# Feed-forward weight sums moved from the context stage to the self-attention heads, and first cross-attention loads reordered

## The chip, the cores and the metric

The kernel runs on one core of one Trainium2 chip. The metric is the device time of one launch in microseconds (us), less is better. The core has a matrix engine (TensorE, PE in the profile, with its weight loads as PEld), a vector engine (VectorE, DVE), an activation engine (ScalarE, ACT), a general engine (GpSimd, POOL) and a queue engine (SyncE, SP) that here only issues DMAs. ACT and POOL issue DMAs too, each on a queue of its own.

## What is computed

One decoder layer on x of 2 x 512 x 512: causal self-attention with 16 heads in 4 groups, cross-attention of 16 heads over a context of 2 x 1024 x 512 with an additive mask and int8 projections, and a feed-forward block whose weights are rounded to -1, 0 and 1. Cut to what matters here:

```python
x = x + attn(layernorm(x))            # q, k with biases and positions, softmax, @ wo
# cross-attention
q = w8a8_linear(layernorm(x), wq, bq) # rows and weights rounded to int8
k = ctx @ wk.T + bk
v = ctx @ wv.T + bv
scores = einsum('bhnd,bhld->bhnl', q, k) / sqrt(32) + mask
x = x + w8a8_linear(softmax(scores) @ v, wo, bo)
# feed-forward
def weight_quant(w):                  # one scale for a whole matrix
    s = 1.0 / clip(mean(abs(w)), 1e-5)
    return clip(round(w * s), -1, 1) / s
h = silu(bit_linear(y, w_gate)) * bit_linear(y, w_up)
x = x + bit_linear(rms_norm(h), w_down)
```

Each scale needs the sum of absolute values of a matrix of 2048 x 512 (w_gate, w_up) or 512 x 2048 (w_down), 12.58 MB in all. The change is about where these sums are taken, and about the first loads of the cross-attention.

## The kernel before

The program is a chain of stages. Each is a block in which the five engines run their own instruction lists, joined by semaphores, and each block ends with a barrier of all engines. What an engine does in a block is done in the order of its list, so a wait holds back all that stands behind it there.

- **Context stage** (`context_block`). `turns` lists the work of PE: transposes of key weights and context rows, 16 key turns ("k": 12 matmuls each, three passes over hi and lo halves), 4 transposes of value weights, then 16 value turns ("v", 12 matmuls each). PE has six banks (NB), so a turn may start when the turn six places back is freed. ACT writes the high half of a key turn (L310), DVE the low half (L347), both into a double buffer `kst`, from which SP stores 2 x 256 KB (L209) into `keys_split`; ACT waits for the store of two keys before. DVE takes value turns out (L325) into the double buffer `vst`, stored by SP (L221, 256 KB); DVE waits for the store of two values before. Among the stores SP issues loads: context rows, value weights, x (2 MB, after key 11), and four pieces of wkv.
- In the same stage POOL loads 24 pieces of 512 KB of the feed-forward weights (L240) into six pieces of `ctx_rows`, which is free once the context is transposed. ACT takes the sum of absolute values of each with one instruction (L288, 128x1024), one after each key turn and up to two in each value turn.
- **Projection stage** (`self_attention_block`): x is normalised, transposed and multiplied into values, and int8 weights of the cross-attention are made.
- **Heads stage** (`heads_block`): a software pipeline. `Plan` cuts the work of one of 4 groups into PER = 32 slots, 4 for each of 8 heads. In slot x PE makes the scores of item x, transposes item x-4 and multiplies item x-9 with values; ACT does `round_pt` (L820), `exponentials` (L810), `round_qk` (L804), `round_out` (L828) and weight splits; DVE does the masked maximum, the low halves and the output sums. Slots -10 to 21 are written out, 22 to 53 are a loop over the groups and then once more written out. `pipe.due(g, x, start)` says for which group a step with that start is due in slot x. An item m = 0..3 of a head has 512, 384, 256 or 128 columns.
- **Cross-queries stage** (`cross_queries_block`): SP loads int8 weights, `packed_k0` (4 x 512 KB) and mask half 0 (1 MB), and then stores eight queries as DVE finishes them (`queries_split`, 2 x 256 KB each), the first four from `xprobsT`, the last four from `late_queries`. Last in the stage it issues mask half 1 (1 MB) and `quad_v0` (512 KB). ACT, after the fourth query, waits for the store of the first and issues the load of `packed_q0` (4 x 256 KB); the last four queries' high halves stand behind it.
- **Cross-attention stage** (`cross_attention_block`): units of 8 items of 128 x 1024 scores; units 0 and 1 use `packed_q0`, `packed_k0`, `quad_v0`, units 2 and 3 the buffers with number 1. DVE adds the mask and takes the maximum (L1578), ACT the exponentials (L1501), PE scores (L1420), transposes (L1433) and products with values (L1449). SP waits first for the stores of all eight queries (`t0.stored`, four semaphores of two queries each), then loads `packed_q1` (4 x 256 KB), `packed_k1` (4 x 512 KB), `quad_v1` and the output weights, then waits for progress of unit 1 to load the next group. POOL rounds the feed-forward weights; it waits for both mask halves first.
- **Tail** (`tail_block`): output projection of the second batch and the feed-forward block.

## Time and profile before

| | us |
|---|---|
| three timed runs | 994.12, 997.13, 997.15 |
| their median | 997.13 |
| the profiled execution | 1001.24 |
| its span | 999.2 |
| context stage, to the first matmul of the next | 0 to 129.05 |
| heads stage | 165 to 548 |
| cross-queries stage | 548.3 to 579.2 |
| cross-attention stage, from | 579.2 |
| TensorE busy | 915.4 (92%) |
| ACT busy | 588.4 (59%) |
| DMA, whole span | 116.36 MB |

The page gives busy times of each engine over the span, and over 40 slices of 25 us. TensorE is the busiest by far, but its share is a mean over stages: it is lowest in the slices of the context stage, around 165 us, around 560 us and in the tail. So the reading goes by stage, with the view of stretches (busy time, granted TensorE clock as a share of full speed, DMA share and rate), then the timeline of an engine in a stretch, which gives for each instruction how long its engine sat idle before it and what ended that.

### The profile page before, as it was taken

The numbers are of one execution on the slowest core, as the hardware profiler recorded it, in microseconds if no ns is written. First come the engines' busy times: TensorE is split into PE (matmuls) and PEld (weight loads), VectorE is DVE, ScalarE is ACT, GpSimd is POOL, SyncE is SP. The second block draws the span as 40 slices with busy tenths as digits, with TensorE's granted clock in tenths as the row PEclk, the third lists the DMA queues.
The fourth block names the chain that finished last, engine by engine and source line by source line (L and its number), as shares of the span: only waits on it lengthen the run. The fifth ranks groups of instructions, "written<-read, shape, count | busy, mean of one in ns | idle before, by whom it ended". The sixth has DMA issues, their size and how long they took to land. (4 is left out here: it accounts for less than half of the span.)

```text
span 999.2 us, 17051 instructions
## 1 busy us (share of the span) xinstructions
PE 915.4 (92%) x5614; PEld 672.2 (67%) x5614; DVE 710.3 (71%) x1607; ACT 588.4 (59%) x1192; POOL 310.2 (31%) x224
## 2 busy tenths in 40 slices
PE   6989777899999999999987678999999999988898
PEld 5867665688888888888866445666666666643444
DVE  3422674689768776877665776888888889757894
ACT  3336341556546554645541666878887888677774
POOL 0023000000000000000000246888978889427740
PEclk9999798999999999999999769999999999989999
DMA  5798761101100100100000999688587741077001
GB/s 177 263 389 314 234 184 53 43 1 54 43 1 23 50 22 0 52 31 0 1 11 0 243 295 240 159 213 189 194 216 190 197 138 55 1 151 145 1 15 71
DMA packets 94292, 116.36 MB, mean 116 GB/s; under 512 B 32672, under 2 KB 61984, under 8 KB 94112
## 3 DMA queue, kind: packets, MB, share of 16 engines
q1 hardware_dynamic: 84640, 82.67, 30.9%
q0 software_dynamic: 9024, 31.99, 9.9%
q10 hardware_dynamic: 576, 1.05, 0.4%
q8 instruction: 28, 0.46, 0.2%
q14 instruction: 24, 0.20, 0.1%
HBM read 83.18 MB, written 26.21 MB: 109 GB/s over the span
## 5 line engine op out<-in xcount | busy, mean ns | idle before, releaser
L1578 DVE CUSTOM_DVE_ANT_0 xprobs<-xscore,mask_half 128x1024 f32<-128x1024 f32 x128 | 155.2, 1215 | 4.8 <-PE xscore L1420 4.6
L1501 ACT ACTIVATE xprobs<-xprobs,xneg_max 128x1024 f32<-128x1024 f32 x128 | 146.3, 1143 | 2.6 <-DVE xneg_max L1578 2.5
L1155 POOL TENSOR_SCALAR norm<-norm,row_inv_scale 128x512 f32<-128x512 f32 x8 | 5.4, 692 | 457.2 <-DVE row_inv_scale L1202 457.2
L1433 PE MATMUL xtrans<-identity,xprobs 128*128 128x128 f32 x1024 | 135.5, 275 | 3.0 <-ACT xprobs L1501 1.2
L1433 PEld LDWEIGHTS xtrans<-identity,xprobs 128*128 128x128 f32 x1024 | 118.9, 142 | 24.9 <-ACT xprobs L1501 7.5
L820 ACT ACTIVATE probsT_hi<-trans_bank 128x128 fp32r<-128x128 f32 (+3 forms) x128 | 55.2, 431 | 117.9 <-PE trans_bank L738 72.9
L1589 DVE COPY xprobsT<-xtrans 128x512 f32<-128x512 f32 x128 | 88.4, 690 | 45.0 <-issue 22.9
L1512 ACT ACTIVATE xprobsT<-xtrans 128x512 f32<-128x512 f32 x128 | 76.4, 597 | 61.3 <-PE xtrans L1433 59.8
L1420 PE MATMUL xscore<-packed_k,packed_q 128*128 128x512 f32 x256 | 98.5, 470 | 11.2 <-PEq L1054 6.4
L810 ACT ACTIVATE probs<-probs,neg_max 128x512 f32<-128x512 f32 (+3 forms) x128 | 71.9, 561 | 44.2 <-DVE neg_max L907 41.3
L1372 POOL TENSOR_SCALAR ffn_weight_rows<-ffn_weight_rows 128x1024 f32<-128x1024 f32 x24 | 87.4, 3642 | 2.2
L1420 PEld LDWEIGHTS xscore<-packed_k,packed_q 128*128 128x128 f32 x256 | 40.7, 199 | 66.0 <-issue 57.2
L1449 PE MATMUL xout_bank<-xprobsT,quad_v 128*32 128x256 f32 x1024 | 82.2, 393 | 0.9 <-DVE xprobsT L1589 0.9
L1375 POOL TENSOR_SCALAR ffn_weight_ternary<-ffn_weight_rows 128x1024 bf16<-128x1024 f32 x24 | 66.6, 2774 | 29.1 <-DMA ternary_wg<-ffn_weight_ternary 14.7
L86 PE MATMUL proj_bank<-normT_hi,qk_weights_hi 128*128 128x512 f32 x160 | 64.8, 405 | 5.9 <-DVE qk_weights_lo L866 5.9
L913 DVE RECIPROCAL inv_denominator<-denominator 128x1 f32<-128x1 f32 x128 | 20.4, 159 | 69.7 <-PE score_bank L88 59.8
L926 DVE TENSOR_TENSOR probsT_lo<-trans_bank,probsT_hi 128x128 fp32r<-128x128 f32 (+3 forms) x128 | 62.2, 486 | 10.4 <-ACT probsT_hi L820 8.8
L87 PE MATMUL proj_bank<-normT_lo,qk_weights_hi 128*128 128x512 f32 x160 | 64.1, 400 | 0.0
L88 PE MATMUL proj_bank<-normT_hi,qk_weights_lo 128*128 128x512 f32 x160 | 64.0, 400 | 0.0
L907 DVE CUSTOM_DVE_ANT_0 probs<-score_bank,causal 128x512 f32<-128x512 f32 (+3 forms) x128 | 60.6, 473 | 3.4 <-PE score_bank L88 3.1
L738 PE MATMUL trans_bank<-identity,probs 128*128 128x128 f32 x320 | 55.9, 273 | 0.7 <-DVE probsT_lo L926 0.6
L86 PE MATMUL proj_bank<-o_weights_hi,attn_outT_hi 128*128 128x512 f32 x128 | 51.1, 399 | 4.8 <-DVE x L946 3.3
(250 smaller groups left out, 2157.8 us busy)
## 6 DMA issues: line engine op xcount, KB each, us to landing
packed_k<-keys_split SPq DMA_DIRECT2D x32, 512.0 KB, 13.9
packed_q<-queries_split SPq DMA_DIRECT2D x28, 256.0 KB, 7.0
keys_split<-key_hi SPq DMA_DIRECT2D x16, 256.0 KB, 4.6
keys_split<-key_lo SPq DMA_DIRECT2D x16, 256.0 KB, 6.0
ctx_rows<-in_wg POOLq DMA_DIRECT2D x8, 512.0 KB, 9.1
ctx_rows<-in_wu POOLq DMA_DIRECT2D x8, 512.0 KB, 7.6
values_scratch<-value_out SPq DMA_DIRECT2D x16, 256.0 KB, 2.3
ctx_rows<-in_wd POOLq DMA_DIRECT2D x8, 512.0 KB, 7.5
```

Of the source, the lines that this page charges most:

```text
L86: nc.tensor.matmul(out, stat_hi, mov_hi, start=start, stop=False)
L87: nc.tensor.matmul(out, stat_hi, mov_lo, start=False, stop=False)
L810: nc.scalar.activation(sl, sl, ACT.Exp, bias=nmax[:, h % 2, i:i + 1], scale=-1.0, accum_out=den[:, h % 2, i:i + 1]).then_inc(s["exp_done"], 1)
L1372: chain.link(nc.gpsimd.tensor_scalar(w, w, -ROUND, 1.0, ALU.add, ALU.min))
L1375: chain.link(nc.gpsimd.tensor_scalar(wtern[:, :], w, -1.0, None, ALU.max))
L1420: last = nc.tensor.matmul(p_s[i % 2][:, n * 512:n * 512 + 512], qp[qq][:, h, q0:q0 + P], kp[qq][:, h, n * 512:n * 512 + 512], start=True, ...
L1433: last = nc.tensor.transpose(p_t[hp][:, h2, t * P:t * P + P], S[u % 2][:, (2 * hp + h2) * HT + t, lb * P:lb * P + P], k.ident[:, :])
L1449: last = nc.tensor.matmul(p_o[u % 2][32 * h:32 * h + 32, 0, :], vp[qq][:, lb, 32 * h:32 * h + 32], PT[:, lb % 4, h, :], start=lb == 0, sto ...
L1501: nc.scalar.activation(sl, sl, ACT.Exp, bias=nmax[:, u % 2, i:i + 1], scale=-1.0, accum_out=den[:, u % 2, i:i + 1]).then_inc(s["exp"], 1)
L1512: nc.scalar.activation(PT[:, lb % 4, 0:2, :], p_t[0][:, :, :], ACT.Copy).then_inc(s["ev_a"], 1)
L1578: nc.vector.tensor_tensor_reduce(S[u % 2][:, i, :], p_s[i % 2][:, :], mask[UNITS[u][1]][:, i % HT, :], -1.0, BIG, ALU.add, ALU.min, nmax[: ...
L1589: nc.vector.tensor_copy(PT[:, lb % 4, 2:4, :], p_t[1][:, :, :]).then_inc(s["ev_v"], 1)
```

## The change

1. The sums of the feed-forward weights leave the context stage. They are taken in the heads stage instead: 12 in each of the 4 groups, 48 pieces of 128x512 (256 KB), all through one buffer `ffn_chunk`. POOL issues each load when ACT has done the sum before. ACT takes a sum at the end of the slots in `SUM_AT`; DVE adds a group's twelve parts to a total once a group.
2. In the cross-queries stage `quad_v0` is loaded right behind `packed_k0`, ahead of mask half 0. Mask half 1 is issued by ACT at the start of the cross-attention stage.
3. The queries' stores get a semaphore each for the first four, and two for the last four. In the cross-attention stage SP waits only for the queries 2 and 3 before it loads `packed_q1`, `packed_k1` and `quad_v1`; it waits for all stores after that. The output weights are loaded behind the whole next group.

```diff
@@ context_block @@
-        SPARE = 6
-        SUMMED = {**{turn: 1 for turn in turns[at[("cT", LC - 1, KC - 1)] + 1:] if turn[0] == "k"},
-                  **{("v", lt, 0): 2 for lt in range(LT)}}
...
-            pool.wait_ge(s_pe, at[("cT", LC - 1, KC - 1)] + 1)
-            for n in range(FFN_PIECES):
-                if n >= SPARE:
-                    pool.wait_ge(s_sum, n - SPARE + 1)
-                pool.dma_start(spare[n % SPARE], ffn_chunk(io, n)).then_inc(s_chunk[n % SPARE], 16)
...
-                sums((what, a, kc))
-            act.wait_ge(s_sum, FFN_PIECES)
@@ heads_block @@
+    SUM_AT = [0, 3, 5, 8, 11, 13, 16, 19, 21, 24, 27, 29]
+    NSUM = len(SUM_AT)
+    chunk = k.sb("ffn_chunk", [P, 512], F32, c)
+    total, parts = k.asum[:, 0:NSUM], k.asum[:, NSUM:2 * NSUM]
...
+    @block.gpsimd
+    def _(pool):
+        for n in range(G * NSUM):
+            if n:
+                pool.wait_ge(s_sum, n)
+            pool.dma_start(chunk[:, :], sum_chunk(n)).then_inc(s_chunk, 16)
...
+        def absolute_sum(turn, n):
+            if n == 0:
+                act.wait_ge(s_total, count(turn, 1, 1))
+            act.wait_ge(s_chunk, count(turn, NSUM * 16, (n + 1) * 16))
+            nc.scalar.activation(chunk[:, :], chunk[:, :], ACT.Abs, accum_out=parts[:, n:n + 1]).then_inc(s_sum, 1)
...
+            for n, x0 in enumerate(SUM_AT):
+                if turn := pipe.due(g, x, x0):
+                    absolute_sum(turn, n)
...
+            if turn := pipe.due(g, x, SUM_AT[-1] + 1):
+                dve.wait_ge(s_sum, count(turn, NSUM, NSUM))
+                dve.wait_ge(s_total, count(turn, 1, 1))
+                nc.vector.tensor_tensor(total, total, parts, ALU.add).then_inc(s_total, 1)
@@ AttentionLoads @@
-        self.stored = [k.sem(f"xq_stored{i}") for i in range(4)]
-        self.all_stored = B * KC // 4 * 2 * 16
+        self.stored = [k.sem(f"xq_stored{i}") for i in range(KC + 2)]
+        self.all_stored = [32] * KC + [64] * 2
@@ cross_queries_block, SP @@
             t0.load_keys(sp, 0, 0)
+            t0.load_values(sp, 0, 0)
             t0.load_mask(sp, 0, 0)
...
-            t0.load_mask(sp, 0, 1)
-            t0.load_values(sp, 0, 0)
@@ cross_attention_block, SP @@
-            for stored in t0.stored:
-                sp.wait_ge(stored, t0.all_stored)
-
+            for i in (2, 3):
+                sp.wait_ge(t0.stored[i], t0.all_stored[i])
             t0.load_queries(sp, 0, 1)
             t0.load_keys(sp, 0, 1)
             t0.load_values(sp, 0, 1)
-            sp.dma_start(k.woT, w8[1]).then_inc(k.s_out_in, 16)
+            for stored, n in zip(t0.stored, t0.all_stored):
+                sp.wait_ge(stored, n)
             for it in range(1, GROUPS):
                 load(it)
+                if it == 1:
+                    sp.dma_start(k.woT, w8[1]).then_inc(k.s_out_in, 16)
@@ cross_attention_block, ACT @@
+            t0.load_mask(act, 0, 1)
             pipe.slots(act, slot)
```

How the order moves. First ACT at the start of the heads stage, before; `probs` are the exponentials, `probsT_hi` the rounded transposes, `group_v_hi` the values' high half:

```order
L810 ACTIVATE probs,denominator<-probs,neg_max 128x512 [waits h_scores_read]
L810 ACTIVATE probs,denominator<-probs,neg_max 128x384 [waits h_scores_read]
L804 ACTIVATE queriesT_hi<-biased_qk 128x512 [waits h_pos_added]
L810 ACTIVATE probs,denominator<-probs,neg_max 128x256 [waits h_scores_read]
L781 ACTIVATE qk_weights_hi<-weights_in 128x512 [waits h_in_w4]
L810 ACTIVATE probs,denominator<-probs,neg_max 128x128 [waits h_scores_read]
L793 ACTIVATE group_v_hi<-v_all 128x512
L820 ACTIVATE probsT_hi<-trans_bank 128x128 [waits h_trans_done]
```

And after:

```order
L805 ACTIVATE probs,denominator<-probs,neg_max 128x512 [waits h_scores_read]
L829 ACTIVATE ffn_chunk,ffn_abs_sums<-ffn_chunk 128x512 [waits h_chunk_in,h_sums_added]
L805 ACTIVATE probs,denominator<-probs,neg_max 128x384 [waits h_scores_read]
L799 ACTIVATE queriesT_hi<-biased_qk 128x512 [waits h_pos_added]
L805 ACTIVATE probs,denominator<-probs,neg_max 128x256 [waits h_scores_read]
L776 ACTIVATE qk_weights_hi<-weights_in 128x512 [waits h_in_w4]
L805 ACTIVATE probs,denominator<-probs,neg_max 128x128 [waits h_scores_read]
L788 ACTIVATE group_v_hi<-v_all 128x512
L829 ACTIVATE ffn_chunk,ffn_abs_sums<-ffn_chunk 128x512 [waits h_chunk_in]
L815 ACTIVATE probsT_hi<-trans_bank 128x128 [waits h_trans_done]
```

A sum stands behind the exponentials of slot 0 and another behind slot 3; each waits for its piece of weights.

Next SP in the cross-queries stage, before; the numbers at the names are those of the buffers:

```order
L1096 DMA q_weight_intT<-int8_weightsT 128x2048
L1036 DMA packed_k0<-keys_split 32x4x1024 x4
L1045 DMA mask_half0<-in_mask 128x2x1024
L1103 DMA queries_split<-xprobsT 128x512 [waits xq_lo]
L1103 DMA queries_split<-xprobsT 128x512
```

And after:

```order
L1106 DMA q_weight_intT<-int8_weightsT 128x2048
L1046 DMA packed_k0<-keys_split 32x4x1024 x4
L1051 DMA quad_v0<-values_scratch 128x8x128
L1055 DMA mask_half0<-in_mask 128x2x1024
L1114 DMA queries_split<-xprobsT 128x512 [waits xq_lo]
L1114 DMA queries_split<-xprobsT 128x512
```

The values now stand ahead of mask half 0 and of all stores of queries.

Last SP over the barrier into the cross-attention stage (the two branches in the middle), before:

```order
L1103 DMA queries_split<-late_queries 128x512
L1045 DMA mask_half1<-in_mask 128x2x1024
L1041 DMA quad_v0<-values_scratch 128x8x128
L1054 UNCONDITIONAL_BRANCH
L1322 UNCONDITIONAL_BRANCH [waits barrier_Pool_Activation_PE_DVE_SP_release]
L1030 DMA packed_q1<-queries_split 32x4x512 [waits xq_stored2,xq_stored3,xq_stored1,xq_stored0]
L1030 DMA packed_q1<-queries_split 32x4x512 x3
L1036 DMA packed_k1<-keys_split 32x4x1024 x4
L1041 DMA quad_v1<-values_scratch 128x8x128
L1357 DMA cross_out_weight_and_scale<-int8_weightsT 128x2048
```

And after:

```order
L1114 DMA queries_split<-late_queries 128x512
L1064 UNCONDITIONAL_BRANCH
L1332 UNCONDITIONAL_BRANCH [waits barrier_Pool_Activation_PE_DVE_SP_release]
L1040 DMA packed_q1<-queries_split 32x4x512 [waits xq_stored3,xq_stored2]
L1040 DMA packed_q1<-queries_split 32x4x512 x3
L1046 DMA packed_k1<-keys_split 32x4x1024 x4
L1051 DMA quad_v1<-values_scratch 128x8x128
```

Two DMAs leave the end of the stage, and the loads of the second buffers wait for two stores' semaphores, not for all.

## Rows read from the trace of the kernel before

**Rows 1.** Stretches: us, then busy of PE, PEld, DVE, ACT, POOL; PEclk, DMA share, GB/s
```profile
16.00:48.50 32.50, 32.50 (x169) 27.58 (x169) 12.32 (x19) 11.60 (x20) 0.00 (x0) 1.00 0.67 214
48.50:110.00 61.50, 49.51 (x209) 40.02 (x208) 15.63 (x25) 30.26 (x54) 15.61 (x24) 0.89 0.96 353
...
200.00:530.00 330.00, 325.69 (x1773) 279.38 (x1772) 252.80 (x772) 174.18 (x462) 0.00 (x0) 1.00 0.07 22
```

**Rows 2.** Timeline of PE, context stage: start us, us, instruction [idle before <-releaser]
```profile
48.46 0.48 PE L86 MATMUL ctx_bank<-ctxT_hi,kv_weightT_hi 128*128 128x512 f32 x1
...
65.54 0.65 PE L86 MATMUL ctx_bank<-ctxT_hi,kv_weightT_hi 128*128 128x512 f32 x1 [4.19 <-DVE key_lo L347]
...
105.45 0.80 PE L86 MATMUL ctx_bank<-kv_weightT_hi,ctxT_hi 128*128 128x512 f32 x1 [7.81 <-DVE value_out L325]
106.05 0.63 PE L87 MATMUL ctx_bank<-kv_weightT_lo,ctxT_hi 128*128 128x512 f32 x1
106.47 0.63 PE L88 MATMUL ctx_bank<-kv_weightT_hi,ctxT_lo 128*128 128x512 f32 x1
...
126.35 0.39 PE L87 MATMUL ctx_bank<-kv_weightT_lo,ctxT_hi 128*128 128x512 f32 x1
126.57 0.39 PE L88 MATMUL ctx_bank<-kv_weightT_hi,ctxT_lo 128*128 128x512 f32 x1
```

**Rows 3.** DMA queues, 48.5 to 110 us: packets, MB, share of 16 engines
```profile
q0 software_dynamic: 3456, 12.58, 54.9%
q1 hardware_dynamic: 7916, 9.05, 41.2%
```

**Rows 4.** The same, 16 to 48.5 us
```profile
q1 hardware_dynamic: 3674, 6.94, 66.8%
```

**Rows 5.** The sums before, by tile: duration ns min/median/max, first and last start
```profile
L288 ACT ACTIVATE ctx_rows<-ctx_rows x24: 1046/1053/1065, 56.2 to 119.4; 128x1024 f32<-128x1024 f32 x24
L288 ACT ACTIVATION_READ_ACCUMULATOR ctx_rows<-ctx_rows x24: 183/188/194, 57.1 to 120.4; 128x1 f32 x24
...
L240 POOL DMA_DIRECT2D ctx_rows<-in_wd x8: 528/528/549, 88.2 to 99.9; - x8
```

**Rows 6.** Waits of ACT, 200 to 530 us: us in total, times, longest
```profile
ACT probsT_hi L820 <- PE trans_bank L738: 70.6, 37, 4.7
ACT probsT_hi L820 <- PE pv_bank L88: 44.8, 26, 3.3
```

**Rows 7.** DMA issues, 165 to 530 us: count, KB each, median us to landing
```profile
weights_in<-in_wo SPq DMA_DIRECT2D x16, 256.0 KB, 2.7
```

**Rows 8.** Timeline of ACT, heads stage: exponentials of a slot 3 and a slot 5
```profile
352.82 0.41 ACT L810 ACTIVATE probs<-probs,neg_max 128x128 f32<-128x128 f32 x1 [0.60 <-DVE neg_max L907]
...
359.21 0.62 ACT L810 ACTIVATE probs<-probs,neg_max 128x384 f32<-128x384 f32 x1
```

**Rows 9.** DMA issues, 548 to 558 us, as rows 7
```profile
mask_half<-in_mask SPq DMA_DIRECT2D x1, 1024.0 KB, 15.3
```

**Rows 10.** DMA queues, 632 to 642 us, where q1 carries one values load
```profile
q1 hardware_dynamic: 1044, 0.53, 17.7%
```

**Rows 11.** Timeline of ACT and its queue, cross-queries stage
```profile
568.86 2.05 ACTq L1030 DMA_DIRECT2D packed_q<-queries_split  x4
571.33 0.72 ACT L1172 ACTIVATE late_queries<-scaled_queries,xq_bias 128x512 fp32r<-128x512 f32 x1 [1.95 <-DVE scaled_queries L1218]
```

**Rows 12.** Timeline of SP's queue, end of the cross-queries stage
```profile
577.81 0.46 SPq L1045 DMA_DIRECT2D mask_half<-in_mask  x1
578.32 0.52 SPq L1041 DMA_DIRECT2D quad_v<-values_scratch  x1
```

**Rows 13.** Timeline of PE, cross-attention stage: the scores of three slots
```profile
610.66 0.73 PE L1420 MATMUL xscore<-packed_k,packed_q 128*128 128x512 f32 x2 [3.71 <-DMA packed_k<-keys_split]
...
616.40 0.73 PE L1420 MATMUL xscore<-packed_k,packed_q 128*128 128x512 f32 x2
...
618.51 0.73 PE L1420 MATMUL xscore<-packed_k,packed_q 128*128 128x512 f32 x2
```

More of the change, by code:

```diff
@@ L171, in context_block @@
         at = {turn: i for i, turn in enumerate(turns)}
-        SPARE = 6
-        SUMMED = {**{turn: 1 for turn in turns[at[("cT", LC - 1, KC - 1)] + 1:] if turn[0] == "k"},
-                  **{("v", lt, 0): 2 for lt in range(LT)}}
-        spare = [raw[:, 2 * i:2 * i + 2, :] for i in range(SPARE)]
-        s_chunk = [k.sem(f"ffn_chunk_in{i}") for i in range(SPARE)]
-        s_sum = k.sem("ffn_chunk_summed")
         key_turns = [turn for turn in turns if turn[0] == "k"]
@@ L280, in _ @@
         def _(act):
-            summed = 0
-            def sums(turn):
-                nonlocal summed
-                for n in range(summed, min(summed + SUMMED.get(turn, 0), FFN_PIECES)):
-                    act.wait_ge(s_chunk[n % SPARE], (n // SPARE + 1) * 16)
-                    nc.scalar.activation(spare[n % SPARE], spare[n % SPARE], ACT.Abs,
-                                         accum_out=k.asum[:, n:n + 1]).then_inc(s_sum, 1)
-                    summed = n + 1
             for i, (what, a, kc) in enumerate(turns):
@@ L311, in _ @@
                                          bias=bk[:, a:a + 1]).then_inc(s_hi, 1)
-                sums((what, a, kc))
-            act.wait_ge(s_sum, FFN_PIECES)
         @block.vector
@@ L1102, in _ @@
                     heads = qd[2 * b + oc // 2, part, 4 * (oc % 2):4 * (oc % 2) + 4]
-                    sp.dma_start(heads.rearrange("h d t -> (h d) t"), f32(qst(part, i))).then_inc(stored[i % 4], 16)
-            t0.load_mask(sp, 0, 1)
-            t0.load_values(sp, 0, 0)
+                    sp.dma_start(heads.rearrange("h d t -> (h d) t"), f32(qst(part, i)))\
+                        .then_inc(stored[i if i < KC else KC + i % 2], 16)
         @block.tensor
@@ L1506, in evacuate @@
                 if isinstance(turn[0], int) and group(turn) == 0 and u == 0 and lb == 0:
-                    for stored in t0.stored:
-                        act.wait_ge(stored, t0.all_stored)
+                    for stored, n in zip(t0.stored, t0.all_stored):
+                        act.wait_ge(stored, n)
                 if (v := earlier(turn, PER, u * LB + lb - 3)) is not None:
@@ L1572, in scores_there @@
                 if isinstance(turn[0], int) and group(turn) == 0 and u == 1 and i == 0:
-                    for stored in t0.stored:
-                        dve.wait_ge(stored, t0.all_stored)
+                    for stored, n in zip(t0.stored, t0.all_stored):
+                        dve.wait_ge(stored, n)
             def mask_and_max(u, i):
@@ L1584, in evacuate @@
                 if isinstance(turn[0], int) and group(turn) == 0 and u == 0 and lb == 0:
-                    for stored in t0.stored:
-                        dve.wait_ge(stored, t0.all_stored)
+                    for stored, n in zip(t0.stored, t0.all_stored):
+                        dve.wait_ge(stored, n)
                 if (v := earlier(turn, PER, u * LB + lb - 3)) is not None:
@@ L2201, in decoder_layer @@
         k.asum = k.sb("ffn_abs_sums", [P, FFN_PIECES])
-        k.wdq, k.wsc = k.sb("ffn_weight_dequant", [P, 3]), k.sb("ffn_weight_scale", [P, 3])
+        weight_scales = k.sb("ffn_weight_scales", [P, 6])
+        k.wdq, k.wsc = weight_scales[:, 0:3], weight_scales[:, 3:6]
         w8 = nc.dram_tensor("int8_weightsT", [2, P, KC, E], BF16, kind="Internal").ap()
```

9 lines of the change are left out of this document (8 added, 1 removed).

## Prediction

> **What bounds the kernel now.** The first view is that of stretches. TensorE (PE) is the busiest engine everywhere, so a change pays only where PE stands still or runs at half its clock. In the heads stage it does neither: of 330 us it is busy 325.69 at granted clock 1.00 [rows 1]. In the context stage it is busy 32.50 of 32.50 us up to 48.5 us, and then 49.51 of 61.50 at a mean clock of 0.89 [rows 1]. What changes at 48.5 us is the DMA: from then to 110 us its share is 0.96 at 353 GB/s, and the queue views say whose it is. POOL's queue (q0) moves 12.58 MB and takes 54.9%, that is the 24 pieces of feed-forward weights; SP's queue (q1) moves 9.05 MB with 41.2% [rows 3]. Before 48.5 us q1 alone had 66.8% [rows 4] and PE never waited.
>
> The timeline of PE shows two stalls in that stretch: 4.19 us until DVE had freed a key bank and 7.81 us until DVE had taken out a value [rows 2]. DVE's and ACT's double buffers wait for stores, and the stores share the DMA engines with the weights. Behind each stall PE runs at the lower of its two clock levels for a while: matmuls start 0.42 us apart (106.05, 106.47) where they start 0.22 us apart later on (126.35, 126.57) [rows 2].
>
> In the cross-attention stage the one long stall is at unit 2: 3.71 us until the second keys have landed, and then two slots take 616.40 - 610.66 = 5.74 us where a slot at full clock takes 618.51 - 616.40 = 2.11 us [rows 13].
>
> **Part 1, the context stage without sums.** Removed are 12.58 MB of DMA, 24 issues of POOL and 24 sums on ACT. What is left from 48.46 us on is 6 key turns, 16 value turns and 16 transposes. A turn is 12 matmuls; I take 0.2275 us for one, between the 0.22 and 0.23 of rows, which is also what fits 121 of them and 48 transposes of 0.104 us into the 32.50 us of [rows 1]. So 264 x 0.2275 + 16 x 0.104 = 61.7 us, and the stage's last matmul ends near 110.2 us in place of 126.8 (it starts at 126.57 [rows 2]). **Gain 16.6 us.** The sum from the other side agrees: 12.0 us of stalls and, at half clock, some 20 matmuls with 0.2 us too much, 4 us.
>
> What could be late next is SP's queue. It still carries 9.05 MB, in 61.7 us 147 GB/s, less than the 214 GB/s of the stretch before, in which PE did not wait [rows 1, 4]. The worst place is the 2 MB of x behind key 11. Keys 12 and 13 wait only for stores that stand ahead of x; key 14 waits for a store behind it, 2.25 MB at the 0.4 MB per us that a full DMA moves, under 6 us. Six banks are 16 us of PE work, so I count no stall. If the stall of 4.19 us and its slow matmuls (2 us) stayed, the gain would be 10.6: that is the lower end.
>
> **Part 2, 48 sums in the heads.** One sum is one ACT instruction and the read of its accumulator. The row is for 1024 columns: 1.05 and 0.19 us [rows 5]. Half the columns are bounded by the same row from above, 1.24, and by half of it from below, 0.62; I take 0.72. That is 35 us of ACT in a stretch in which ACT is busy 174.18 of 330 us [rows 1] and stands 70.6 + 44.8 us waiting for PE's transposes and products [rows 6]. PE in turn needs ACT's output two slots later (double buffers). So the ACT work is hidden, cost 0 on the path; uncovered it would be the whole 35 us.
>
> The added wait is for the piece: behind it on ACT stand the next slot's transposes and exponentials, for which DVE and then PE wait. A round is: sum done, POOL's issue 0.53 us for 512 KB [rows 5], landing. The nearest landing is that of 256 KB in this very stage, 2.7 us [rows 7]; pieces come one at a time, so the DMA share of 0.07 [rows 1] grows little. With the sum 0.53 + 2.7 + 0.7 = 3.9 us. The shortest distance between two places in SUM_AT is two slots, 359.21 - 352.82 = 6.4 us [rows 8]. So the piece is there. At the start of the stage, where PE still waits for the first heads, a sum may push the chain once or twice: **cost 0.5 us**, range 0 to 3. DVE's one addition per group costs 0.2 us beside DVE's free time, nothing on the path.
>
> Here a rule speaks against the change. The rows show POOL's issues at a steady 0.53 us, in a stage with little DVE work [rows 5]; none shows POOL issuing in the heads. The Trainium skill, page "SBUF — State Buffer", section "SBUF: two separate sides", says that a DMA issued by GpSimd can be held up while VectorE runs in a mode that takes the port they share, and gives 3.1 us for one that takes 0.62 alone. By an estimate from that page a round would be 6.4 us, just the shortest distance, and the sum would not change; held up more often it would be the rival below.
>
> **Part 3, the cross-queries stage.** SP's last two issues of the stage, 0.46 and 0.52 us [rows 12], leave it, so its barrier can come 1.0 us sooner. Against that the values now go ahead of mask half 0. Mask half 0 lands 15.3 us after its issue [rows 9], which is about when the first query's store is issued, so what is put ahead of the two adds to both. A values load takes 17.7% of 10 us, 1.8 us of all engines [rows 10]. The first store then lands some 2 us later, and ACT, which waits for it ahead of its last four queries, had only 571.33 - 568.86 - 2.05 = 0.4 us to spare [rows 11]. So ACT's and DVE's last queries come 1 to 1.5 us later, and the barrier moves by -1.0 + 1.1. **Net 0**, range -1.0 (the store is not delayed) to +1.2.
>
> **Part 4, the second keys.** The second keys are 2 MB behind 1 MB of queries, and the DMA engines are busy without a break until they have landed, so issuing them sooner gains little by itself; mask half 1 competes for the same engines from ACT's queue. What is really gone from ahead of them are the values, 1.8 us [rows 10], and the order in which mask, stores and queries share. The stall of 3.71 us shrinks to some 1.5 us, 2.2 us gained. The slow slots behind it cost 5.74 - 2 x 2.11 = 1.5 us [rows 13]. PE stood still for shorter times elsewhere without falling in clock, so I count most of this too: **gain 3.5 us**, range 0 (no sooner, with the stall kept) to 5.2 (stall and slow slots gone). Mask half 1 lands late enough to matter only if its load takes over 10 us; the output weights are needed 250 us later, no cost.
>
> **Sum.** -16.6 + 0.5 + 0 - 3.5 = -19.6 us. Against the profiled execution of 1001.24 us (span 999.2) that is 981.6. The median of the timed runs is 4.1 us lower than the profiled one, so 997.13 - 19.6 = **977.5 us**.
>
> **The rivals.**
> 1. Bandwidth is what bounds the second keys, and the values ahead of the queries' stores cost a full microsecond: parts 3 and 4 give +1.0 and 0. Time 997.13 - 16.6 + 0.5 + 1.0 = 982.0. For it: the full DMA. Against: 1.8 us of DMA work really is gone from ahead of the keys. Chance 0.20.
> 2. The context stage keeps one stall behind x: gain 10.6 in place of 16.6, time 983.5. Against it stands the clean stretch to 48.5 us, with 1 MB loads among the same stores. Chance 0.08.
> 3. All goes well: barrier 1.0 sooner, stall and slow slots gone, no cost in the heads: -16.6 - 1.0 - 5.2 = -22.8, time 974.3. Chance 0.12.
> 4. Slower: the single buffer paces the heads. Twelve pieces a group fill about 90 us, 7.5 us each. If a round (issue, landing, sum) takes longer, ACT waits in its order with the heads' work behind it, and each microsecond over 7.5 costs 48 us over the stage. Break-even with the rest is 7.9 us a round, twice my 3.9; at 8.5 us the time is 997.13 - 20.1 + 48 = 1025. By the page's rule above a round nears that but does not pass it. Chance 0.04, 0.01 of it for a mild form that ends within 0.3% of before.
> 5. The change misses its aim otherwise: PE stalls in the heads behind delayed ACT instructions, 5 us or so over the stage: 982.5. Against it, the waits of that stretch name ACT nowhere as what released PE. Chance 0.06.
>
> **Chances.** My forecast, 975.5 to 980.5, has 0.50. The range must take in rivals 1, 2 and 3: **973.5 to 984.0 us** leaves out some 0.15: rival 4 and the far ends of the others. Within 0.3% (3 us, about what a measurement of this kernel can tell from no change) needs a cost of 17 us from somewhere: 0.01, a mild form of rival 4. Faster 0.96, slower 0.03.
>
> **What would show it.** In the profile after: PE dense from 16 to 110 us with clock 1.00, the projection stage's first matmul near 112 us in place of 129; q0 empty in that stretch. In the heads no wait of PE on ACT, and few waits of ACT on the weights' piece; a row of ACT's waits on that piece of 20 us or more speaks for rival 4. The sums 0.7 us each. The heads stage as long as before. Cross-queries stage within 1 us of 30.9 us. The wait of the scores on the second keys 1 to 2 us; near 4 it is rival 1, none is rival 3. Wrong would be the forecast if the context stage still ends after 115 us, or if the heads stretch by more than 3 us.

## The result, and the profile after

| | before | after |
|---|---|---|
| median of the timed runs, us | 997.14 (994.12 to 999.63, 4 runs) | 981.54 (979.89 to 983.23, 4 runs) |
| ratio of the times, 95% interval | | 0.9842 (0.9821 to 0.9862) |
| profiled execution, us (its span) | 1001.24 (999.2) | 980.05 (978.0) |

The kernel is 15.6 us faster in the medians and 21.2 us in the two profiled executions. The forecast was 977.5 (973.5 to 984.0), with a sum of -19.6 us: the median lies 4.0 us above the forecast, inside the range and outside the inner band of 975.5 to 980.5.

The stretches that answer to [rows 1], the last one shifted with its stage (columns: us, busy of PE, PEld, DVE, ACT, POOL, PEclk, DMA share, GB/s):

```profile
16.00:48.50 32.50, 32.50 (x170) 27.60 (x169) 12.62 (x19) 11.90 (x21) 0.00 (x0) 1.00 0.65 210
48.50:110.00 61.50, 61.50 (x280) 50.85 (x278) 29.38 (x62) 8.40 (x14) 0.00 (x0) 1.00 0.61 197
184.00:514.00 330.00, 325.10 (x1767) 278.42 (x1766) 252.60 (x774) 198.97 (x550) 23.11 (x43) 1.00 0.19 56
```

In the context stage PE is now busy 61.50 of 61.50 us at granted clock 1.00, where it was busy 49.51 at 0.89. The DMA share fell from 0.96 to 0.61. In the heads ACT has 25 us more to do and PE as much as before.

The timeline of PE at the end of the context stage, against the last lines of [rows 2]:

```profile
109.63 0.39 PE L88 MATMUL ctx_bank<-kv_weightT_hi,ctxT_lo 128*128 128x512 f32 x1
111.69 1.50 PE L402 MATMUL y_bank<-identity,v_all 128*128 128x128 f32 x12 [1.67 <-PEq L140]
```

The last matmul starts at 109.63 in place of 126.57, and the projection stage's first at 111.69 in place of 129.05: 17.4 us sooner. The waits between 48 and 112 us say what became of the stores:

```profile
ACT key_hi L287 <- DMA keys_split<-key_lo: 14.6, 5, 6.9
DVE value_out L300 <- PE ctx_bank L88: 10.9, 8, 2.0
DVE value_out L300 <- DMA values_scratch<-value_out: 6.6, 5, 3.3
```

The same two waits in the kernel before, 48 to 129 us:

```profile
ACT key_hi L310 <- DMA keys_split<-key_lo: 11.0, 3, 5.1
DVE value_out L325 <- DMA values_scratch<-value_out: 25.1, 10, 10.0
```

And what stood ahead of its two stalls, timelines of ACT and DVE:

```profile
64.01 0.69 ACT L310 ACTIVATE key_hi<-ctx_bank,key_bias 128x512 fp32r<-128x512 f32 x1 [5.09 <-DMA keys_split<-key_lo]
...
104.71 0.69 DVE L325 TENSOR_TENSOR value_out<-ctx_bank,value_bias 128x512 f32<-128x512 f32 x1 [9.53 <-DMA values_scratch<-value_out]
```

Before, ACT sat idle 5.09 us and DVE 9.53 us until a store had landed, and behind them PE stalled (65.54 and 105.45 in [rows 2]); the sums on ACT were not what held them up there. Now DVE's waits for stores of values are 6.6 us in place of 25.1, and it waits longer for PE. ACT still waited up to 6.9 us for a store of keys, longer than before, but no row of PE waiting for a bank is left in this stretch: the six banks cover it. No run took the transfers away and left the sums on ACT, or the other way round, so that it is the transfers rests on these rows.

The tile view of a piece in the heads (durations ns min/median/max; first and last start), against [rows 5]:

```profile
L829 ACT ACTIVATE ffn_chunk<-ffn_chunk x48: 612/616/632, 163.5 to 499.3; 128x512 f32<-128x512 f32 x48
L829 ACT ACTIVATION_READ_ACCUMULATOR ffn_chunk<-ffn_chunk x48: 185/188/193, 164.0 to 499.9; 128x1 f32 x48
L676 POOL DMA_DIRECT2D ffn_chunk<-in_wg x16: 537/537/597, 148.0 to 436.7; - x16
...
DMA to landing us min/median/max: 2.8/3.3/4.5
```

The landing is counted from the start of the issue, so the issue's 0.54 us is in it. The read of the accumulator begins before the sum's instruction has ended: from the start of the one to the end of the other it is 0.71 us, and the next instruction of ACT starts 0.61 us after the sum (218.87, 219.39 and 219.48 in experiment 3). A round is 3.3 + 0.7 = 4.0 us; 3.9 was forecast, 6.4 was there. In this execution no wait of ACT on a piece has a row. POOL waited 321.8 us for ACT's sums, which costs nothing.

The second keys, timeline of PE, against [rows 13]:

```profile
591.56 0.73 PE L1432 MATMUL xscore<-packed_k,packed_q 128*128 128x512 f32 x2
...
593.66 0.73 PE L1432 MATMUL xscore<-packed_k,packed_q 128*128 128x512 f32 x2
594.70 1.09 PE L1445 MATMUL xtrans<-identity,xprobs 128*128 128x128 f32 x8 [0.30 <-ACT xprobs L1513]
```

There is no wait on packed_k any more and no slow slot behind it.

The time by stage, from PE's timeline. The second pair are later profiles of the same two kernels, taken among the experiments. I took the second because the profiled execution of before was slower than the four timed ones beside it.

| part, up to | forecast | first pair (1001.24, 980.05) | second pair (997.75, 981.90) |
|---|---|---|---|
| projection stage's first matmul | -16.6 | 129.05 to 111.69: -17.4 | 128.76 to 112.59: -16.2 |
| heads' last matmul | +0.5 | 416.95 to 419.03: +2.1 | 417.30 to 420.16: +2.9 |
| cross-attention's first scores | 0 | 33.51 to 33.50: 0.0 | 33.98 to 33.52: -0.5 |
| its last scores | -3.5 | 274.45 to 269.85: -4.6 | 270.85 to 269.38: -1.5 |
| last stage's first gate matmul | none | 36.45 to 35.12: -1.3 | 36.31 to 35.44: -0.9 |
| span | -19.6 | -21.2 | -16.1 |

The changed kernel was profiled a third time (983.46): the same rows are 113.22, 420.73, 33.53, 270.00 and 35.44, against the second profile of before -15.5, +3.4, -0.5, -0.9 and -0.9. Each pair is one draw.

### The profile page after: what moved, and what is told of

The parts are those of the page before. It is cut to its first block and busy times, and to the rows that moved or that the text cites. A ratio compares the mean times of both kernels' runs of the same rounds, so it can differ in the third digit from the quotient of the medians.

```text
span 978.0 us, 17179 instructions
## 1 busy us (share of the span) xinstructions
PE 908.8 (93%) x5614; PEld 667.8 (68%) x5614; DVE 711.1 (73%) x1612; ACT 589.6 (60%) x1240; POOL 320.4 (33%) x248
## 5 line engine op out<-in xcount | busy, mean ns | idle before, releaser
L676 POOL DMA_DIRECT2D ffn_chunk<-in_wg x16 | 8.7, 542 | 251.0 <-POOLq L342 145.2
```

## The experiments

The theory after the result: the context stage gave all that was forecast; the heads lost 2 us and not 0.5; the values' new place cured the stall on the second keys. The rivals: the sums cost more than they seem to; the sooner issue of the second keys is the cure; parts 3 and 4 are worth nothing.

**1. Parts 1 and 2 alone**, twice. All hunks of the change in the cross-queries and the cross-attention stage are undone:

```diff
-            t0.load_values(sp, 0, 0)
             t0.load_mask(sp, 0, 0)
...
+            t0.load_mask(sp, 0, 1)
+            t0.load_values(sp, 0, 0)
...
+            for stored in t0.stored:
+                sp.wait_ge(stored, t0.all_stored)
             t0.load_queries(sp, 0, 1)
```

> Parts 1 and 2 of the change alone: the sums go to the heads, the loads of the cross-attention stand as in the kernel before. My theory of the changed kernel (context stage -17, heads +2, second keys -4.8): the first matmul of the projection stage at 111.7 us as in the changed kernel, the cross-queries stage some 15.3 us sooner than before, the second keys' stall of 3.7 us back, so about 982 to 985 us. Rival, that the second keys' stall went because the sums were moved (the stage then begins in another state of the queues): no stall, about 979 to 981, and parts 3 and 4 worth nothing. Rival, that the order of the loads gave back something in the cross-queries stage: under 982 with the stall there.

> Parts 1 and 2 alone once more, beside the changed kernel on one chip, in more rounds, since the first time its median (981.49) was no longer than the changed kernel's (981.54). Stalls on the second keys seen so far with the old order of the loads: 3.71, 1.59, 1.93 and 2.33 us, and the cross-attention 4.6, 1.0, 3.1 and 2.3 us longer than in the changed kernel. Theory: parts 3 and 4 are worth about 2 us (mean of these less nothing in the cross-queries stage), so a median of 983 to 984 beside 981.5, and a stall on packed_k again. Rival: the loads' order is worth nothing in the median, 981 to 982.

Measured: 981.49 (980.46 to 983.75, 4 runs) and 981.46 (978.00 to 982.22, 5 runs). The projection stage begins at 111.61 and 110.99. The second keys' stall is back, the timeline of PE in the first, then in the second:

```profile
590.52 1.21 PE L1429 MATMUL xscore<-packed_k,packed_q 128*128 128x512 f32 x2 [1.93 <-DMA packed_k<-keys_split]
591.52 1.91 PE L1442 MATMUL xtrans<-identity,xprobs 128*128 128x128 f32 x8
...
594.20 0.73 PE L1429 MATMUL xscore<-packed_k,packed_q 128*128 128x512 f32 x2
```

```profile
591.99 0.72 PE L1429 MATMUL xscore<-packed_k,packed_q 128*128 128x512 f32 x2 [1.58 <-DMA packed_k<-keys_split]
```

In the first the stall is 1.93 us and the slot behind it runs at 1.2 GHz (8 transposes 1.91 us, where 1.03 is usual); in the second it is 1.58 us with no slow slot. From first to last scores these take 272.98 and 271.35 us, the changed kernel 269.85, 270.00 and 269.38. So the stages show a gain from parts 3 and 4 as the theory has it, but the medians show none: the theory's 982 to 985 and 983 to 984 missed. Of the rivals, that of the first run (under 982 with the stall there) and that of the second (981 to 982) hold as far as the time goes. Experiment 4 says where the rest is.

**2. Two kernels again**, for second profiles: the changed kernel twice, the kernel before once, with no edit.

> The changed kernel once more, unaltered, beside the others on one chip, for a second profile of it. My theory now: its heads stage took 381.4 us in the first profile because of chance, a wait of TensorE of 0.5 us on probsT_lo at 220 us and spells at 1.2 GHz; another execution shows 378.5 to 382.5 us there, and the 0.5 us wait can be absent. Rival, that the wait is the sums' price: the wait stands at the same place again. The time 980 to 983.5 us either way.

> The kernel before once more, unaltered, for a second profile of it. The profiled execution that the prediction went by took 1001.24 us, above all timed ones (993.1 to 999.6). Theory: the stall on the second keys (3.71 us there) and the half-clock spells vary from execution to execution, so this one, if it takes 993 to 997 us, shows a stall of 1.5 to 3 us or fewer half-clock matmuls; the gain of the loads' part is then nearer to 3 us than to 4.8. Rival: the stall is 3.5 us or more again and the difference lies in other places, the heads or the context stage.

> The changed kernel for the third time, on the same chip as parts 1 and 2 alone. Expected by every theory: 981.5 (980 to 983.5), no stall on packed_k. What its third profile tells is the clock in the heads: 11 slow matmuls of 512 columns in both profiles of the kernel before, 15 and 25 in the first two of the changed kernel; theory, that the spells come by chance and more often than before: between 8 and 31 again, and the heads 379 to 384 us.

Measured: changed kernel 981.61 (979.52 to 983.46, 5 runs) and 981.63 (979.39 to 982.85, 5 runs); kernel before 997.53 (995.66 to 1000.99, 10 runs). The kernel before, timeline of PE at the second keys:

```profile
608.85 0.72 PE L1420 MATMUL xscore<-packed_k,packed_q 128*128 128x512 f32 x2 [1.59 <-DMA packed_k<-keys_split]
609.42 1.03 PE L1433 MATMUL xtrans<-identity,xprobs 128*128 128x128 f32 x8
...
610.95 0.73 PE L1420 MATMUL xscore<-packed_k,packed_q 128*128 128x512 f32 x2
```

The stall of 3.71 us that part 4 was priced by is 1.59 us here, and nothing runs slow behind it. Between its first and last scores this execution takes 270.85 us, 3.6 less than the other. The heads of both took the same 379.3 us. So the theory that the stall varies holds, and the rival (3.5 us or more again) does not. Of the changed kernel's two, the wait of 0.5 us on probsT_lo is absent in both; the heads took 382.71 us, just over the 378.5 to 382.5 expected, and then 382.12, within the 379 to 384 expected.

**3. What the sums cost in the heads**: no sums at all; all pieces loaded but one column of each summed; each sum taken twice.

```diff
-            pool.dma_start(chunk[:, :], sum_chunk(n)).then_inc(s_chunk, 16)
...
-                    absolute_sum(turn, n)
```

```diff
-            nc.scalar.activation(chunk[:, :], chunk[:, :], ACT.Abs, accum_out=parts[:, n:n + 1]).then_inc(s_sum, 1)
+            nc.scalar.activation(chunk[:, 0:1], chunk[:, 0:1], ACT.Abs, accum_out=parts[:, n:n + 1]).then_inc(s_sum, 1)
```

```diff
+            nc.scalar.activation(chunk[:, :], chunk[:, :], ACT.Abs, accum_out=parts[:, n:n + 1]).then_inc(s_once, 1)
+            act.wait_ge(s_once, count(turn, NSUM, n + 1))
             nc.scalar.activation(chunk[:, :], chunk[:, :], ACT.Abs, accum_out=parts[:, n:n + 1]).then_inc(s_sum, 1)
```

> The changed kernel without the FFN weights' sums at all (no chunk is loaded, no sum taken, a constant stands for the total, so its FFN scales are not the reference's). My theory: the heads lose about 2 us to the sums, half by the weights' transfers that share with a chunk's and by ACT's sum standing ahead of the rounding of the probabilities in the first group, half by a spell at half the clock; the half that is the clock's may stay. So 1 to 2 us under the changed kernel, about 979.5 to 980.5, with no wait of TensorE on probsT_lo over 0.1 us. Rival, that the sums cost nothing and the whole 2 us are the clock's: the same time as the changed kernel within 0.5 us, and the heads as long. Rival, that 48 sums of 0.8 us cost ACT's time all through the heads: 5 us or more under it.

> The changed kernel with all 48 chunks loaded, but only one column of each summed, so that ACT spends about 0.35 us less on each sum (its FFN scales are not the reference's). Without any sums the median was 980.22 (changed kernel 981.5), with the sums taken twice 991.05. Theory, that what the sums cost is ACT's time and not the transfers': 980.0 to 981.0, like the kernel without sums. Rival, that it is the chunks' transfers beside the weights' that cost: 981.5 or more.

> The changed kernel with each of the 48 sums of the heads taken twice, one after the other, on the same chunk (0.80 us more of ACT each, 38 us in all; the result is the same). Theory, that ACT has room in the heads: the heads stage grows by less than 3 us, 1 to 3 us on the time. Rival, that ACT's queue is near the path and the single sums already cost a part of their time: 10 us or more. A stall of TensorE on probsT_lo, neg_max or proj_bank would show which of ACT's results comes late.

Measured: without sums 980.22 (979.74 to 980.64, 4 runs), ratio to before 0.9842 (0.9811 to 0.9874); short sums 980.01 (978.62 to 982.98, 5 runs), 0.9846 (0.9820 to 0.9872); taken twice 991.05 (987.29 to 994.84, 9 runs), 0.9942 (0.9921 to 0.9962). The changed kernel had 0.9842 (0.9821 to 0.9862), 0.9845 (0.9821 to 0.9870) and 0.9849 (0.9823 to 0.9875), so the first two can't be told from it, though both times came out as the theory had them. Doubled, the sums cost 9.4 us, clear of noise: the theory (1 to 3) missed, and the rival (10 or more) too, by less.

ACT is busy 189.6 us over the heads before and without sums, 217.0 us with single sums and 250.7 us with doubled ones. The first 27 us cost PE a wait of 0.5 us at most, the next 34 did, and not the 38 that the expectation had.

The waits of PE on the transposes' input in the heads, of the changed kernel (first profile, then the third), of the one without sums and of the one with doubled sums, each from its own view (us in total, times, longest):

```profile
PE trans_bank L733 <- DVE probsT_lo L930: 1.1, 4, 0.5
```

```profile
PE trans_bank L733 <- DVE probsT_lo L930: 0.6, 3, 0.2
```

```profile
PE trans_bank L726 <- DVE probsT_lo L920: 0.6, 3, 0.2
```

```profile
PE trans_bank L734 <- DVE probsT_lo L933: 5.8, 7, 2.3
PE score_bank L86 <- DVE neg_max L914: 4.3, 6, 1.2
```

With single sums PE waits as long as with none (0.6 us, which is also the figure of before), but for one wait of 0.5 us in the first profile. With doubled sums it waits 5.2 us more here and 1.2 us more for neg_max (3.1 in the changed kernel). These and 0.4 us at the queries are 6.8 of the 9.9 us by which the heads are longer (392.01 against a mean of 382.1). The rest is no wait: the idle times of PE in this stage add up to 19.1 us against 12.2 to 12.8 in the changed kernel, and what is left is PE's own running time.

That single wait, in the timelines of ACT, DVE and PE of the changed kernel:

```profile
218.33 0.63 ACT L781 ACTIVATE o_weights_hi<-weights_in 128x512 fp32r<-128x512 f32 x1 [1.63 <-DMA weights_in<-in_wo]
...
218.87 0.62 ACT L829 ACTIVATE ffn_chunk<-ffn_chunk 128x512 f32<-128x512 f32 x1
...
219.39 0.19 ACT L829 ACTIVATION_READ_ACCUMULATOR ffn_chunk<-ffn_chunk 128x1 f32 x1
...
219.48 0.36 ACT L815 ACTIVATE probsT_hi<-trans_bank 128x256 fp32r<-128x256 f32 x1
...
219.87 0.42 DVE L930 TENSOR_TENSOR probsT_lo<-trans_bank,probsT_hi 128x256 fp32r<-128x256 f32 x1 [0.83 <-ACT probsT_hi L815]
...
220.44 0.41 PE L733 MATMUL trans_bank<-identity,probs 128*128 128x128 f32 x2 [0.53 <-DVE probsT_lo L930]
```

ACT stood 1.63 us for a piece of the output weights (0.71 at this place in the kernel before), and the sum, next in its order, put the rounding of the probabilities off by its 0.6 us more. PE waited 0.53 us for it. The eight other profiles of kernels with full single sums lack it (0.6, 3, 0.2 in each). The median landing of the output weights is 3.0 us in this profile, 2.7 before [rows 7], and 2.7 or 2.8 in those eight.

**4. What the heads' length follows.** This is a reading of all the profiles. In the heads stage I counted PE's 512-column matmuls that took 0.58 us or more; they run at the 1.2 GHz level (0.63 us, 0.43 us apart, where 0.39 and 0.235 are usual).

| kernel (profile) | slow matmuls | heads, us |
|---|---|---|
| parts 1 and 2 alone, first | 8 | 378.93 |
| before, first and second | 11, 11 | 379.35, 379.32 |
| short sums | 12 | 379.73 |
| values on POOL's queue | 12 | 379.85 |
| parts 1 and 2 alone, second | 13 | 380.49 |
| changed kernel, first | 15 | 381.38 |
| no sums | 19 | 381.61 |
| changed kernel, third and second | 24, 25 | 382.12, 382.71 |
| waits for all stores | 25 | 382.55 |
| values late | 31 | 384.57 |
| mask half 1 on SP's queue | 32 | 384.70 |

The length goes with the slow matmuls and not with the sums: the kernel without sums lies among those that have them. Waits can't be the cause either. PE's idle times in this stage, added up, are 12.2 us in twelve of these thirteen profiles and 12.8 in the changed kernel's first; all of the rest is PE's own running time. Such a spell, in windows of 4 us (columns as above), of the changed kernel's third profile, and the same place in the second profile of parts 1 and 2 alone:

```profile
487.00:491.00 4.00, 1.95 (x12) 1.24 (x11) 3.39 (x11) 3.90 (x11) 0.54 (x1) 1.00 0.18 66
491.00:495.00 4.00, 3.83 (x13) 3.15 (x14) 3.52 (x13) 2.09 (x7) 0.54 (x1) 0.69 0.00 0
...
503.00:507.00 4.00, 2.22 (x13) 1.83 (x12) 3.02 (x10) 1.16 (x4) 0.00 (x0) 0.90 0.00 0
507.00:511.00 4.00, 4.00 (x14) 3.12 (x14) 0.00 (x0) 0.23 (x1) 0.00 (x0) 0.68 0.00 0
```

```profile
488.00:492.00 4.00, 1.98 (x14) 1.55 (x12) 3.39 (x13) 2.38 (x7) 0.00 (x0) 1.00 0.19 66
492.00:496.00 4.00, 4.00 (x20) 3.36 (x20) 2.02 (x10) 2.33 (x8) 0.54 (x1) 1.00 0.15 54
...
500.00:504.00 4.00, 2.22 (x17) 1.94 (x16) 2.82 (x11) 1.16 (x4) 0.00 (x0) 1.00 0.00 0
504.00:508.00 4.00, 4.00 (x21) 3.24 (x22) 0.80 (x4) 0.86 (x2) 0.00 (x0) 1.00 0.02 4
```

Both executions have the same waits of PE there, 2.0 us for the queries and 1.8 us for x, in windows in which PE is busy 1.95 to 2.22 of 4 us. Behind them the granted clock falls in one and not in the other.

These late spells are in none of the four profiles with the old order of loads, and in seven of the ten with the new values' place or the sooner issue. The loads in question come after the heads, so I know of no way from one to the other, and four against ten is little (the ten count the doubled sums, which the table leaves out: 20 slow matmuls, 392.01 us). Open is, then, whether parts 3 and 4 are really worth nothing in the median or whether their gain of 2 to 3 us in their own stages met an excess of 2.4 us in the heads by chance (means 382.1 and 379.7).

**5. Which part of the loads' order cures the stall**: the values late again, with the sooner issue kept; and the values early, with SyncE waiting for all stores. Both keep the new places of mask half 1 and of the output weights.

```diff
             t0.load_keys(sp, 0, 0)
-            t0.load_values(sp, 0, 0)
             t0.load_mask(sp, 0, 0)
...
                         .then_inc(stored[i if i < KC else KC + i % 2], 16)
+            t0.load_values(sp, 0, 0)
```

```diff
-            for i in (2, 3):
-                sp.wait_ge(t0.stored[i], t0.all_stored[i])
+            for stored, n in zip(t0.stored, t0.all_stored):
+                sp.wait_ge(stored, n)
             t0.load_queries(sp, 0, 1)
```

> The changed kernel, but the first values of the cross-attention are loaded behind all stores of the queries, as before; the second queries and keys still go after the stores of their own heads. Theory A, that the values' 2 MB ahead of the second keys made the stall before: the stall on packed_k before the scores of the third unit comes back in part, 1.5 to 3.5 us, the time 1.5 to 4 us over the changed kernel. Theory B, that the sooner issue cured it: no stall, the same time as the changed kernel, or up to 1 us less since the first stores no longer wait behind mask and values in the queue.

> The changed kernel, but SyncE waits for all stores before it issues the second queries and keys, as before; the values are still loaded behind the first keys. Theory A, that the values' absence ahead of them cured the stall: the second queries are issued up to 1 us later, the stall stays under 1 us, the time within 1 us of the changed kernel. Theory B, that the sooner issue cured it: stall of 2 us or more, time 2 to 4 us over the changed kernel.

Measured: 985.12 (982.37 to 987.02, 4 runs; ratio 0.9885, 0.9847 to 0.9922) and 981.94 (980.77 to 983.48, 4 runs; 0.9864, 0.9830 to 0.9897). The values late, PE's scores and SP's queue:

```profile
597.68 0.72 PE L1432 MATMUL xscore<-packed_k,packed_q 128*128 128x512 f32 x2 [2.33 <-DMA packed_k<-keys_split]
```

```profile
566.57 0.46 SPq L1051 DMA_DIRECT2D quad_v<-values_scratch  x1
567.50 7.65 SPq L1040 DMA_DIRECT2D packed_q<-queries_split  x4
575.20 2.12 SPq L1046 DMA_DIRECT2D packed_k<-keys_split  x4
```

All stores waited for, SP's queue (the stage's first scores are at 565.42):

```profile
569.62 2.00 SPq L1040 DMA_DIRECT2D packed_q<-queries_split  x4
571.66 2.31 SPq L1046 DMA_DIRECT2D packed_k<-keys_split  x4
```

Theory A holds (the values are 512 KB, not the 2 MB that one expectation has). With the values early the second queries go out 4.2 us after the stage's first scores, as late as before, and there is no stall (first to last scores 270.26 us). With the values behind the stores the stall is 2.33 us although the issue begins 0.1 us before the first scores: the four issues of the queries then take 7.65 us in place of 1.93, and the keys are issued 7.6 us after the first scores, no sooner than before (7.8 and 6.6). So this run does not test sooner keys; the other one does. In it the second keys land 26.5 us after the stage's first scores, in the changed kernel 24.8 to 26.3, and the scores that need them stand at 27.3: issuing them 4 us sooner made them land at most 1.8 us sooner, which nothing waited for. Over all profiles, the stall (1.58 to 3.71 us) is in each of the five with the values behind the stores and in none of the nine others. Those five land the keys after 28.7 to 31.0 us. The first kernel's profiled execution also holds 31 slow matmuls in its heads, so it is no price for the values' place.

**6. Two places that might still cost**: the second mask half issued by SyncE behind the stores, as before; the first values on POOL's queue.

```diff
+            t0.load_mask(sp, 0, 1)
...
-            t0.load_mask(act, 0, 1)
```

```diff
-            t0.load_values(sp, 0, 0)
             t0.load_mask(sp, 0, 0)
...
+            vs = t0.vd.rearrange("b (r q) t p c -> (b r) q p t c", r=2)[0, 0]
+            pool.dma_start(t0.vp[0][:, :, :], vs).then_inc(t0.s_v_pool, 16)
```

> The changed kernel with the second mask half issued by SyncE behind the last stores, as before, instead of by ACT at the start of the cross-attention. Theory: SyncE's end of the cross-queries stage comes 0.5 us later (stage 31.6 instead of 31.15 us from its first issue to the first scores, at a clock like the changed kernel's), the mask half lands 0.5 us or more sooner after the stage's start, so VectorE's wait of 1.20 us at the second unit shrinks; nothing else moves, since TensorE did not wait there: 0 to 0.5 us over the changed kernel. Rival: that wait does cost, 0.5 to 1 us under it.

> The changed kernel, but the first values are issued by GpSimd on its own queue, behind its last step of the cross-queries stage, instead of by SyncE ahead of the first mask half. Theory, that the values ahead of the queries' stores hold up their landing and so ACT's issue of the first queries by 1.1 us and the stage by 0.7 us, and that only their absence ahead of the second keys cures the stall: the cross-queries stage 0.5 to 0.7 us shorter from its first SyncE issue to the first scores, no stall on packed_k, 0.5 us under the changed kernel. Rival: the values, now in flight beside the stores and the mask, put the stores or the second keys off all the same: as long as the changed kernel or up to 1.5 us longer.

Measured: 982.82 (979.52 to 986.25, 4 runs) and 981.27 (979.06 to 983.15, 5 runs), neither to be told from the changed kernel. The cross-queries stage, from SP's first issue to the first scores, with two points in it:

| | ACT's issue of the first queries | end of SP's last store issue | first scores |
|---|---|---|---|
| before, both profiles | +20.51, +20.49 | +29.41, +29.63 | +31.16, +31.63 |
| parts 1 and 2 alone, both profiles | +19.79, +20.79 | +28.40, +29.70 | +30.06, +31.37 |
| values late | +20.47 | +29.39 | +30.49 |
| changed kernel, three profiles | +21.59, +21.76, +22.26 | +30.55, +30.58, +30.57 | +31.15, +31.18, +31.17 |
| waits for all stores | +21.65 | +29.97 | +30.56 |
| mask half 1 on SP's queue | +21.76 | +30.66 | +31.87 |
| values on POOL's queue | +22.24 | +30.50 | +31.10 |

From the last store's issue to the first scores it is 1.66 to 2.00 us with two issues behind, 1.10 and 1.21 with one and 0.6 with none, so the two cost 1.1 to 1.4 us. With the values behind the stores ACT's issue is at +20.4 in the mean (19.8 to 20.8) and the last store at +29.3 (28.4 to 29.7); with the values ahead of or beside them at +21.9 (21.6 to 22.3) and +30.5 (30.0 to 30.7), on whichever queue they stand: they put the two off by some 1.5 and 1.2 us, and the last kernel's rival held. Mask half 1 on SP's queue ended VectorE's wait at the second unit, as expected, and made the stage's first scores 0.7 us later. No version here beats the changed kernel.

## Why the prediction was right, and where it was not

- **Part 1** (-16.6): right, -17.4 and -16.2 in the two pairs. The projection stage begins at 110.89 to 113.22 us in all twelve profiles without sums in the context stage, forecast near 112. No stall took the place of the two that went, and the waits ahead of the two were for stores, as read. Rival 2 did not come. The estimate behind x (under 6 us) was short, the keys' stores there took 8.1 to 9.1 us to land in the first profile and ACT waited 6.9, but the six banks covered that too.
- **Part 2** (+0.5): right in what it priced, the sums. They took 0.71 us each (0.72 taken), inside PE's slack, with one wait of 0.5 us in one profile of nine. That the round came out near too (4.0 for 3.9) is in part two errors that cancel: the forecast added the issue to a landing that holds it, and took that landing as 2.7 where it is 3.3. The doubled sums show how near the edge is: 34 us more on ACT cost 9.4. Rivals 4 and 5 did not come; that rival 5's time (982.5) is near the median is chance, since the stalls that it named were not there. The rule of the Trainium skill, page "SBUF — State Buffer", section "SBUF: two separate sides", on issues of GpSimd held up by VectorE, did not show: 537 ns was the median of 48 issues and 597 the longest, with DVE busy 252.60 of 330 us. Whether VectorE ran in such a mode there, no row tells. Wrong was the line "the heads stage as long as before". It is 2.0 to 3.4 us longer in the changed kernel's three profiles, and that is PE's clock and not its waits (experiment 4). The prediction had counted the clock only where it saw stalls.
- **Part 3** (net 0): right, with both halves near what was put: -1.0 came out as -1.1 to -1.4, +1.1 as some +1.2 between the means, where single profiles of one kind lie up to 1.3 us apart.
- **Part 4** (-3.5): right in its mechanism and mis-sized. The values ahead of the queries and keys were the cause, as it assumed, and the sooner issue gained little, as it said. But the whole stall went, and not 2.2 of 3.7 us; this made -4.6 in the first pair. And the stall is no constant: 3.71, 1.59, 1.93, 1.58 and 2.33 us in five executions with the values late. Against the second profile of before the stage gives -1.5. Rival 1 (bandwidth bound, nothing gained) is refuted by the traces, although it named the median almost to the microsecond (982.0).
- **From the last scores to the first gate matmul** (no term): 0.9 to 1.3 us less. PE's idle time there is the same (5.2 us in both kernels' first profiles), so it is the clock. It goes with the place of the values: 35.9 to 36.5 us in the five profiles with them behind the stores, 35.1 to 35.6 in the nine others. Why stays open.
- **From the sum to the time**: this is the step that failed in the forecast of 977.5. The sum was read from an execution of 1001.24 us, with a stall longer than in any other profile, and then taken from the median of 997.13. Against the profiled execution it gave 981.6, measured 980.05 (1.6 less); against the median it was 4.0 too low. The second pair, of ordinary executions, tells where they went: -16.1 is 3.5 short of the sum. The heads' clock took 2.4, part 4 gave 2.0 less, the context stage 0.4 less; the cross-queries stage gave 0.5 and the last stage 0.9 more.

## What to carry to other kernels

A wait read in one execution is one draw: where a term rests on a DMA wait of a few microseconds, take a second profile of the kernel before, or size the gain by the range, and never subtract a slow execution's stall from the median. Moving work off a stage whose DMA engines are full and whose TensorE stalls pays in full; the idle time of the engine that takes the work (here 115 us on ACT) is not all free: 27 us more of it busy cost at most 0.5, the next 34 cost 9. What is put ahead of others in a full queue is what those wait for: the place decided, and issuing 4 us sooner brought a landing at most 1.8 us sooner that nothing waited for. A stage's length is compared only beside its waits and its clock: here the same waits went with 378.9 to 384.7 us.

## What the runs showed of the hardware that was not expected

- Behind the same wait of some 2 us in the heads, TensorE's granted clock fell to the 1.2 GHz level in some executions (0.69 over 4 us) and stayed at 2.4 GHz in others of the same kernel. It made the heads of one kernel 381.4 to 382.7 us, and of all kernels with single sums or none 378.9 to 384.7.
- A set of four issues on SyncE's queue took 1.93 us, and 7.65 us with a values load of 512 KB just ahead of it. With mask and values issued 5 to 6 us ahead it took 2.73 to 3.48 us in four profiles.
- VectorE waited 1.20 us at the second unit (below, timeline of DVE, changed kernel; the view names POOL, which waits for the mask half that ACT's queue brings), and PE's slots did not move by 0.1 us.

```profile
576.78 1.23 DVE L1591 CUSTOM_DVE_ANT_0 xprobs<-xscore,mask_half 128x1024 f32<-128x1024 f32 x1 [1.20 <-POOLq L1399]
```
